# A four-layer graph network: the node phases between the edge loops rewritten as chunks of two blocks that can run inside the loops

## The chip, the cores and the metric

One core of a Trainium2 chip. The metric is the device time of one execution in microseconds, as the median of several; the time of the kernel before is 5867.7 us.

## What is computed

A graph of 6250 nodes with 128 features and 106250 edges, sorted by target. Four layers follow each other, each added to its input and layer-normalized:

```python
def layernorm(x): return (x - mean(x)) / sqrt(var(x) + 1e-5)

# layer 0: attention with 4 heads
p = x @ W_proj                                    # (N, 4, 32)
s = leaky_relu(src_score[src] + tgt_score[dst], 0.2)
w = exp(s - max(s));  att = w / (segment_sum(w, dst)[dst] + 1e-16)
x = layernorm(x + segment_sum(p[src] * att, dst) + bias)
# layer 1: messages and a self term
agg = segment_sum(x[src] @ W_msg.T, dst) / max(deg, 1)
h = relu(x @ W_self.T + b_self + agg)
x = layernorm(x + (layernorm(h) * gamma + beta))
# layer 2: attention whose softmax runs over the edges of each SOURCE
e = leaky_relu((x @ w_i)[dst] + (x @ w_j)[src], 0.01)
alpha = segment_softmax(e, src)
x = layernorm(x + relu(segment_sum(alpha * x[src], dst)))
# layer 3: one of 4 relations per edge, maximum per target
msg = x[src] @ weight[r] + bias[r]                # r = the edge's type
x = layernorm(x + (x @ weight[4] + bias[4] + segment_max(msg, dst)))
```

## The kernel before

**Tiling.** Nodes lie in 49 blocks of 128 (6272 with padding). Edges lie in tiles of 128; 8 tiles make a group, there are 104 groups, and a turn of an edge loop does RING = 4 groups, so there are 26 turns (LAPS). The lists are laid out for TG = 7 times GP = 16, that is 112 groups; the last eight hold only padding edges whose target is far beyond the last node. Because edges are sorted by target, the targets of a group span fewer than W = 96 nodes; `gmin` holds each group's first node (its base), capped at 6272 - 96 = 6176.

**Stages.** The program is a list of stages, each a block that all engines enter and leave together:

```python
for stage in (edge_lists, table0, exact0, edges0, close0, open1, edges1, close1, open2, exact2, edges2v_wide,
              edges2v_near, table2, edges2, close2, open3, edges3, take_maxima, exact3, finish):
```

`exact0`, `exact3` and `edges2v_wide` are branches for other inputs that do nothing here. An edge loop (`edges0` to `edges3`) takes for each tile the 128 source rows from a table in HBM with one indirect DMA on the GpSimd queue (L480, four groups ahead), makes weights on VectorE and ScalarE, a 0/1 matrix of targets on VectorE, and sums by target in a matmul on TensorE; the result is added to columns of ACC, features on partitions and nodes along the free axis. `edges2v_near` sums the exponentials of layer 2 by source.

**Node phases.** After a loop come two stages over the nodes. Both go in NODE_TURNS = 7 turns of two halves, four blocks and three, with two sets of buffers, so that one half's transposes run under the other's arithmetic.
- `close0` (L1616): ScalarE copies the sums and their denominators (L1650, L1651), TensorE turns them (L1662, L1663), VectorE divides, adds bias and x (L1688 to L1694) and takes moments (L1596, L1600, L1602). `open1`: one square root for all nodes, then per half normalization on VectorE, a transpose, the self term's matmul (L1771) and its bias as a matmul of one row (L1772), a store of the rows to table 1.
- `close1`: the message matmul (L1830), then both normalizations' steps on VectorE (L1845 to L1863, moments). `open2`: rows, scores, their three bfloat16 parts. `exact2` makes a store for the wide branch. `table2` multiplies the rows by the reciprocal sums and stores them with two score columns.
- `close2`, then `open3`: rows and the five relation matmuls (L2118 for four of them, L2119 for the fifth and L2120 for its bias), additions on VectorE (L2088), and stores to table 3.
- `take_maxima`: 49 gathers of the running maxima. `finish`: mixing, moments, one root, scaling, and one store of everything.

A guard value (the largest weight possible) and a scan over 6272 nodes on one partition (L744), which turns the counts of edges into the place of each node's last edge, stand at the end of `edges0`.

Of the kernel before, what the change touches and what calls it, by code (L numbers as in the profile page):

```python
# [7 lines left out]
BF = mybir.dt.bfloat16  # L8
# [7 lines left out]
P = 128  # L16
# [14 lines left out]
LAPS = K // (U * RING)  # L31
AHEAD = U * RING
# [9 lines left out]
SPREAD = 60.0  # L42
NODE_TURNS = 7
# [5 lines left out]
class Chain:  # L49
# [5 lines left out]
    def step(self, ins):  # L55
        self.n += 1
        ins.then_inc(self.sem, 1)
        self.eng.wait_ge(self.sem, self.start + self.n)

# [11 lines left out]
def build(nc, x, xT, src, dst, etype, w_proj, a_src, a_tgt, bias0, w_msgT, w_selfT, b_self,  # L71
# [3 lines left out]
    with ctx:  # L75
# [20 lines left out]
        CUMD = dram("edges_up_to", (NP,))  # L96
# [3 lines left out]
        T2 = dram("table2", (NP, D + 2))  # L100
# [7 lines left out]
        DEN = XBUF[0:DR, :]  # L108
# [3 lines left out]
        AGG = BIG[:, 2 * WIDE:2 * WIDE + NP].rearrange("p (b f) -> p b f", f=D)  # L112
        OLO = BIG[:, 3 * WIDE:3 * WIDE + U * P].rearrange("p (u n) -> p u n", u=U)
        IDX3 = BIG[:, 4 * WIDE - KP:4 * WIDE].bitcast(I32)
        LO = BIG[:, 3 * WIDE + 4096:3 * WIDE + 4096 + KP]
        HI = BIG[:, 3 * WIDE + 4096 + KP:3 * WIDE + 4096 + 2 * KP]
# [14 lines left out]
        FLAG = sb("FLAG", [P, 4], I32)  # L131
# [21 lines left out]
        SEL = sb("SEL", [P, 2, U, W])  # L153
        PROD = sb("PROD", [P, 2 * KP])
# [20 lines left out]
        IOTAP = PS[7][:, 0:W]  # L175
# [25 lines left out]
        def edge_lists():  # L201
# [11 lines left out]
            bm = sb("bm", [P, TG])  # L213
            NPAD = KP * P - E
# [10 lines left out]
            with nc.Block() as block:  # L225
# [30 lines left out]
                @block.gpsimd  # L256
                def _(pool):
                    g.memset(far, FAR)
                    g.memset(neg[:], -1)
                    g.memset(zero, 0)  # L260
                    g.drain().then_inc(pads, 1)
                    g.iota(IOTA[:], [[1, P]], base=0, channel_multiplier=0,
                           allow_small_or_imprecise_dtypes=True)
                    g.iota(ipart, [[1, 1]], base=0, channel_multiplier=1,
                           allow_small_or_imprecise_dtypes=True)
                    g.iota(PART[:], [[1, 1]], base=0, channel_multiplier=1,
                           allow_small_or_imprecise_dtypes=True)
                    g.drain().then_inc(iotas, 1)
                    pool.wait_ge(red_in, 1)
                    g.partition_all_reduce(SC[:, 4:6], SC[:, 2:4], P, RMAX).then_inc(red_out, 1)  # L270

                @block.vector
                def _(dve):
# [5 lines left out]
                    v.tensor_scalar(IDENT[:], IOTA[:], ipart, None, ALU.is_equal).then_inc(ident_ready, 1)  # L279
                    dve.wait_ge(rows_in, 64)  # L280
# [14 lines left out]
                    dve.sem_inc(base_ready, 1)  # L295
                    ch.step(v.tensor_copy(gexp[:].rearrange("g (i u) -> g i u", u=U), per(gmin[:], U)))
# [30 lines left out]
                    ch.step(v.tensor_scalar(SC[:, 5:6], SC[:, 5:6], 0.0, None, ALU.is_gt))  # L327
                    ch.step(v.tensor_copy(FLAG[:, 0:2], SC[:, 4:6]))
# [21 lines left out]
        def table0():  # L350
# [8 lines left out]
            with nc.Block() as block:  # L359
# [53 lines left out]
                def _(dve):  # L413
# [43 lines left out]
                    ch.step(v.tensor_tensor(SC[:, 1:2], SC[:, 10:11], SC[:, 11:12], ALU.add))  # L457
                    ch.step(v.tensor_tensor(SC[:, 1:2], SC[:, 1:2], SC[:, 0:1], ALU.add))
                    is_wide(ch, SC[:, 1:2], FLAG[:, 2:3])
                    ch.step(v.scalar_tensor_tensor(SHIFT0[:], SC[:, 0:1], SLOPE0, SC[:, 0:1], ALU.mult, ALU.max))  # L460
                    ch.step(v.tensor_scalar(NSHIFT0[:], SHIFT0[:], -1.0, None, ALU.mult))

# [62 lines left out]
        def add_window(dve, w, q, sum_chain, before, den_chain=None):  # L525
# [3 lines left out]
            if den_chain is not None:  # L529
                dve.wait_ge(den_chain, before)  # L530
                v.tensor_tensor(DEN[:, ds(w, W)], DEN[:, ds(w, W)], PS[2 + q][0:DR, 0:W],
                                ALU.add).then_inc(den_chain, 1)


# [29 lines left out]
        def keep_loading(sp, reg, pss, table, n, placed_rows, terms, row_in, win_in):  # L564

            sp.wait_ge(placed_rows, ahead(pss, 0, 0) + 2)
            sp.wait_ge(terms, ahead(pss, 0, 0) + 2)
            load_windows(sp, reg, 0, 0, table, n, row_in, win_in)
            with sp.Fori(0, LAPS) as turn:
                for b in range(RING):  # L570
                    at = sp.snap(turn * RING + (b + 1), min_val=1, max_val=GROUPS)
                    sp.wait_ge(placed_rows, ahead(pss, turn, b) + 2)
                    sp.wait_ge(terms, ahead(pss, turn, b) + 2)
                    pass_wait(sp)
                    load_windows(sp, reg, at, (b + 1) % 2, table, n, row_in, win_in)

# [6 lines left out]
        def node_terms(q, n):  # L583

            for u in range(U):
                last = t.matmul(PS[4 + q][:, u * 3 * n:(u + 1) * 3 * n], SELT[:, q, u * P:(u + 1) * P],
# [3 lines left out]

        def take_terms(to, q, n):

            return v.tensor_reduce(to, PS[4 + q][:, 0:U * 3 * n].rearrange("p (u r h) -> p u h r", r=3, h=n),
                                   AXX, ALU.add)


        def edges0():
# [4 lines left out]
            red_in, red_out, guard_in, guard_out = sem("e0_red_in"), sem("e0_red_out"), sem("e0_gin"), sem("e0_gout")  # L602
            gathered = [sem(f"e0_gathered{b}") for b in range(RING)]
            cum_ready, cum_out = sem("e0_cum"), sem("e0_cumout")
# [3 lines left out]
            CUM = BIG[0:1, 3 * WIDE:3 * WIDE + NP]  # L608
            WEP = PS[6][:, 0:2 * U * H].rearrange("p (q u h) -> p q u h", q=2, u=U)
            STEPS = 9  # L610
            with nc.Block() as block:
                @block.sync
                def _(sp):
                    reg = sp.alloc_register("e0_sp_base")
                    with sp.Fori(0, passes(sp)) as pss:
                        store_places(sp, placed, pss, row_out)
                        keep_loading(sp, reg, pss, T0W, 3 * H, hot, terms, row_in, win_in)
                    sp.wait_ge(cum_ready, 1)
                    sp.dma_start(CUMD.unsqueeze(0), CUM).then_inc(cum_out, 16)
                    sp.wait_ge(cum_out, 16)  # L620

                @block.scalar
                def _(act):
                    first_indices(SRC, ic_ready)
                    with act.Fori(0, passes(act)) as pss:
                        with act.Fori(0, LAPS) as turn:
                            for b in range(RING):
                                i, q = number(pss, turn, b), b % 2
                                act.wait_ge(z_ready, i + 2)
                                a.activation(WEP[:, q], ZL[:, q], ACT.Exp, bias=NSHIFT0[:]).then_inc(w_ready, 1)  # L630
                                act.wait_ge(made, i + 1)
                                act.wait_ge(pe_done, i + 1)
                                a.copy(SELB[:, q], SEL[:, q]).then_inc(copied, 1)
                                next_indices(act, SRC, pss, turn, b, rows_used, ic_ready)
                    act.wait_ge(guard_in, 1)
                    a.activation(SC[:, 3:4], SC[:, 2:3], ACT.Exp, bias=NSHIFT0[:]).then_inc(guard_out, 1)

                @block.gpsimd
                def _(pool):
                    gather_rows(pool, T0, D + H, ic_ready, opened, gathered, rows_used, 0)  # L640
                    pool.wait_ge(red_in, 1)
                    g.partition_all_reduce(SC[:, 1:2], SC[:, 0:1], P, RMAX).then_inc(red_out, 1)

                @block.tensor
                def _(pe):

                    t.matmul(PS[1][:, 0:W], ZERO[:, 0:P], ZERO[:, 0:W], start=True, stop=True)
                    t.matmul(PS[3][0:DR, 0:W], ZERO[:, 0:DR], ZERO[:, 0:W], start=True,
                             stop=True).then_inc(pe_done, 2)
                    pe.sem_inc(terms, 2)  # L650
                    with pe.Fori(0, passes(pe)) as pss:
# [4 lines left out]
                        with pe.Fori(0, LAPS) as turn:  # L656
                            for b in range(RING):
                                i, q = number(pss, turn, b), b % 2
                                pe.wait_ge(hot, ahead(pss, turn, b) + 4)
                                pe.wait_ge(win_in[1 - q], loads_of(pss, turn, b + 1) * 16)  # L660
                                pe.wait_ge(z_ready, i + 1)
                                node_terms(1 - q, H).then_inc(terms, 1)
                                pe.wait_ge(sel_ready, i + 1)
                                pe.wait_ge(added, i + 1)
                                for u in range(U):
                                    t.matmul(PS[q][:, 0:W], GW[:, q, u, :], SEL[:, q, u, :], start=u == 0, stop=u == U - 1)  # L666
                                pe.wait_ge(copied, i + 1)
                                pe.wait_ge(parts, i + 1)
                                for u in range(U):
                                    last = t.matmul(PS[2 + q][0:DR, 0:W], WE3[:, q, u, :], SELB[:, q, u, :],  # L670
                                                    start=u == 0, stop=u == U - 1)
                                last.then_inc(pe_done, 1)

                @block.vector
                def _(dve):
                    regs = [dve.alloc_register(f"e0_base{q}") for q in range(2)]
                    v.memset(ACC[:], 0.0).then_inc(acc_chain, 1)
                    v.memset(DEN[:], 0.0).then_inc(den_chain, 1)
                    v.memset(SHIFT[:], 0.0)
                    v.memset(WE3[:], 1.0)  # L680
# [5 lines left out]
                    dve.sem_inc(z_ready, 1)  # L686
                    dve.reg_load([regs[1]], BASE[0:1, 0:1])
                    np_ = passes(dve)
                    with dve.Fori(0, np_) as pss:
# [6 lines left out]
                        with dve.Fori(0, LAPS) as turn:  # L696
                            for b in range(RING):
                                i, q = number(pss, turn, b), b % 2
                                k = tiles_of(dve, turn, b)
                                cg = Chain(dve, chain, i * STEPS)  # L700
                                window_of(dve, regs[q], turn, b)
# [1519 lines left out]
```

## Time and profile before

| | us |
|---|---|
| median of 3 runs | 5867.7 (5866.6 to 5868.91) |
| profiled execution, its time | 5856.07 |
| profiled execution, its span | 5854.2 |
| mean granted clock of TensorE, share of 2.4 GHz | 0.529 |
| PE busy | 2647.3 (45%) |
| VectorE busy | 2087.1 (36%) |
| ScalarE busy | 578.1 (10%) |
| GpSimd busy | 3359.7 (57%) |

PE is TensorE's matmuls and PEld its weight loads, DVE is VectorE, ACT ScalarE, POOL GpSimd, SP SyncE. Each stage is followed by a barrier, so the stages can be told apart by time, and a stretch of the trace is one stage. PEclk 0.50 is 1.2 GHz.

### The profile page before, as it was taken

The page shows a single profiled execution, that of the slowest core. Times are in us where ns is not written, and L with a number is a line of the kernel's source. Part 1 is how long each engine was busy: PE and PEld are TensorE (multiplying, and loading weights), DVE is VectorE, ACT ScalarE, POOL GpSimd, SP SyncE. Part 2 cuts the span into 40 slices and gives each one's busy share as a digit, 9 for nine tenths or more (in the row PEclk, how much of TensorE's full clock was granted, in tenths as well). Part 3 has the DMA queues.
Part 4 walks back from the last instruction along what each step waited for, and adds up shares of the span by engine and source line. Part 5 has one row for each costly group of instructions (what it writes and reads, how often), then busy time and mean ns, then how long its engine had stood idle before and what let it go on. Part 6 is the DMA issues. An engine that isn't in the chain of part 4 may idle for free. (4 is left out here: it accounts for less than half of the span.)

```text
span 5854.2 us, 64028 instructions
## 1 busy us (share of the span) xinstructions
PE 2647.3 (45%) x16227; PEld 2398.6 (41%) x16227; DVE 2087.1 (36%) x5384; ACT 578.1 (10%) x1463; POOL 3359.7 (57%) x3551
## 2 busy tenths in 40 slices
PE   3444444445333333336999433343337533333320
PEld 3444444424333333226999333333333333333320
DVE  3544444452111111355666433333341222222224
ACT  1111111110000000001222000000000011111110
POOL 1777777704777777401222477777740377777761
PEclk6555555555555555555555555555555555655555
DMA  3333333311222222113222233333321255555541
GB/s 80 81 74 74 73 74 74 72 36 40 53 53 52 52 52 53 30 0 68 84 85 85 74 73 72 73 72 73 73 49 51 81 131 131 132 131 131 133 113 35
DMA packets 412469, 435.39 MB, mean 74 GB/s; under 512 B 131660, under 2 KB 300961, under 8 KB 412273
## 3 DMA queue, kind: packets, MB, share of 16 engines
q0 software_dynamic: 108064, 224.09, 16.7%
q1 hardware_dynamic: 304374, 210.99, 13.5%
q14 instruction: 23, 0.19, 0.0%
q8 instruction: 8, 0.13, 0.0%
HBM read 351.93 MB, written 84.13 MB: 74 GB/s over the span
## 5 line engine op out<-in xcount | busy, mean ns | idle before, releaser
L480 POOL DMA_INDIRECT G<-table,IC x3328 | 3149.7, 946 | 1109.4 <-issue 1041.0
L789 PE MATMUL PS<-SEL,G 128*128 128x96 f32 x1664 | 384.7, 426 | 662.1 <-DMA G<-table,IC 648.0
L1426 PE MATMUL PS<-SEL,G 128*128 128x96 f32 x1664 | 387.1, 427 | 625.1 <-DVE SEL L1469 625.1
L789 PEld LDWEIGHTS PS<-SEL,G 128*128 128x128 f32 x1664 | 362.7, 330 | 684.2 <-issue 669.8
L666 PE MATMUL PS<-SEL,GW 128*128 128x96 f32 x1664 | 387.8, 428 | 530.5 <-DVEq L720 530.5
L1426 PEld LDWEIGHTS PS<-SEL,G 128*128 128x128 f32 x1664 | 362.8, 330 | 633.2 <-DVE SEL L1469 473.7
L666 PEld LDWEIGHTS PS<-SEL,GW 128*128 128x128 f32 x1664 | 362.7, 330 | 540.1 <-DVEq L720 540.1
L1583 DVE TENSOR_TENSOR_SCAN GW<-BIG,GW,PS 128x512 f32<-128x512 bf16 x208 | 266.3, 1280 | 779.2 <-PE PS L1558 747.0
L1558 PE MATMUL PS<-IDENT,G 128*128 128x128 f32 x832 | 204.6, 427 | 676.3 <-DMA G<-table,IC 676.3
L1558 PEld LDWEIGHTS PS<-IDENT,G 128*128 128x128 f32 x832 | 163.1, 223 | 714.6 <-DMA G<-table,IC 526.5
L1255 POOL TENSOR_TENSOR GW<-BIG,WE 128x392 f32<-128x392 f32 x104 | 121.5, 1169 | 514.4 <-ACT WE L1242 433.4
L528 DVE TENSOR_TENSOR BIG<-BIG,PS 128x96 f32 x315 | 79.6, 253 | 902.0 <-PE PS L789 853.4
L1260 PE MATMUL PS<-GW,G 128*128 128x49 f32 x1680 | 377.3, 412 | 6.0 <-POOL GW L1255 6.0
L1260 PEld LDWEIGHTS PS<-GW,G 128*128 128x128 f32 x1680 | 371.2, 333 | 6.2 <-issue 6.2
L513 DVE TENSOR_TENSOR SEL<-PS,REL 128x768 f32<-128x768 f32 x312 | 296.2, 949 | 55.7 <-issue 54.7
L1462 DVE TENSOR_TENSOR Z<-Z,G 128x8 f32<-128x8 f32 x104 | 18.2, 175 | 612.9 <-DMA G<-table,IC 612.8
L580 DVE TENSOR_SCALAR SELT<-ROWS,PART 96x1024 bf16<-96x1024 bf16 x314 | 171.0, 545 | 106.6 <-issue 83.9
L1545 PE MATMUL PS<-IDENT,GW 128*128 128x128 f32 x840 | 195.8, 413 | 1.4 <-DVEq L1587 1.4
L1545 PEld LDWEIGHTS PS<-IDENT,GW 128*128 128x128 f32 x840 | 178.9, 228 | 1.7 <-DVEq L1587 1.7
L2099 POOL COPY XBUF<-G 128x512 f32 (+1 forms) x14 | 7.8, 560 | 268.5 <-DVE G L2083 268.5
L709 DVE TENSOR_TENSOR Z<-Z,G 128x32 f32<-128x32 f32 x104 | 20.2, 194 | 328.5 <-DMA G<-table,IC 328.1
L715 DVE TENSOR_TENSOR GW<-G,PS 128x1024 f32<-128x1024 f32 x104 | 127.0, 1221 | 26.3 <-ACT PS L630 26.0
(302 smaller groups left out, 3464.5 us busy)
## 6 DMA issues: line engine op xcount, KB each, us to landing
ROWS<-edge_places SPq DMA_DIRECT2D x314, 192.0 KB, 2.9
running_max<-BIG SPq DMA_DIRECT2D x105, 512.0 KB
G<-table,IC POOLq DMA_INDIRECT x3328, 2.5
G<-source_in_block SPq DMA_DIRECT2D x105, 256.0 KB
BIG<-run_mask SPq DMA_DIRECT2D x104, 256.0 KB, 4.6
table<-BIG SPq DMA_DIRECT2D x28, 256.0 KB
table<-BIG SPq DMA_DIRECT2D x28, 192.0 KB, 2.3
WIN<-target_terms SPq DMA_DIRECT2D x209, 0.6 KB, 2.2
```

The lines of the kernel that those rows point to most:

```text
L480: pool.indirect_dma_start(out=G[:, b, u, 0:width], out_offset=None, in_=table, in_offset=bass.IndirectOffsetOnAxis(ap=IC[:, b * U + u:b * ...
L513: return v.tensor_tensor(SEL[:, q], times(IOTAP, U), per(REL[:, ds(k, U)], W), ALU.is_equal)
L580: return v.tensor_scalar(SELT[:, q, :], ROWS[:, q, :], PART[0:W, 0:1], None, ALU.is_equal)
L666: t.matmul(PS[q][:, 0:W], GW[:, q, u, :], SEL[:, q, u, :], start=u == 0, stop=u == U - 1)
L715: cg.step(v.tensor_tensor(GW[:, q].rearrange("p u (h f) -> p u h f", h=H), G[:, b, :, 0:D].rearrange("p u (h f) -> p u h f", h=H), per(WEP ...
L789: last = t.matmul(PS[q][:, 0:W], G[:, b, u, 0:D], SEL[:, q, u, :], start=u == 0, stop=u == U - 1)
L1255: g.tensor_tensor(HOTW[:, q], BLOCK[:, q], per(WE[:, q, :, 0], NB), ALU.mult).then_inc(hot_ready, 1)
L1260: last = t.matmul(PS[0][:, 0:NB], PLACE[:, q, u, :], HOTW[:, q, u, :], start=False, stop=False)
L1426: last = t.matmul(PS[q][:, 0:W], G[:, b, u, 0:D], SEL[:, q, u, :], start=u == 0, stop=u == U - 1)
L1545: last = t.transpose(PS[4 + 2 * q + u // 4][:, (u % 4) * P:(u % 4 + 1) * P], RM[:, q, u * P:(u + 1) * P], IDENT[:])
L1558: last = t.transpose(PS[2 * q + u // 4][:, (u % 4) * P:(u % 4 + 1) * P], G[:, b, u, 0:D], IDENT[:])
L1583: v.tensor_tensor_scan(RM[:, q, h * 512:(h + 1) * 512], MB[:, q, h * 512:(h + 1) * 512], PS[2 * q + h][:], before, ALU.min, ALU.max).then_ ...
```

## The change

1. Loops. `edges0`, `edges1` and `edges2` do 3 turns (FIRST) as before. Then, by a flag read on each engine, either 23 turns (CHUNKS) that each end with all node steps of one chunk of two blocks (turn - 3), or 23 plain turns.
2. New stages `again0`, `again1`, `again2` do those 23 chunks in a loop of their own when the flag is set, and nothing else. `rest0`, `rest1`, `rest2` do the last three blocks. The node steps (functions `copy_sums` to `store_rows3`) are the same in all of these places and use single buffers (NSA, NYS, NSX, NST). Moments, root and scaling are done per chunk; the scaled rows are written by ScalarE.
3. The flag: `FLAG[:, 4]` is 1 when a group's base lies below what the chunks of its turn may already have taken; `FLAG[:, 5]` also when the spread of layer 0's scores is over 19.
4. The scan and the store of counts go; `rest0` gets the counts with two matmuls. The self terms' biases are added by VectorE, not by a matmul. The rows of table 1 are stored from ScalarE's queue.
5. `table2` gives way to `store_sums`, which writes only the reciprocal of each source's sum as one column of table 2 (4 bytes a node); the rows are stored by the chunks. The numerators of layer 2's weights are kept from `edges2v_near` in NUM (one more 128x8 addition a group, which waits for the previous group's exponential), so `edges2` needs no terms of the target nodes. The store of `exact2` is made only for the wide branch.
6. `take_maxima` and `finish` become one stage: 13 parts of four blocks, each with its own root and scaling (on ScalarE) and its own store, behind the gathers.

```diff
-        for stage in (edge_lists, table0, exact0, edges0, close0, open1, edges1, close1, open2, exact2, edges2v_wide,
-                      edges2v_near, table2, edges2, close2, open3, edges3, take_maxima, exact3, finish):
+        for stage in (edge_lists, table0, exact0, edges0, again0, rest0, edges1, again1, rest1, exact2, edges2v_wide,
+                      edges2v_near, store_sums, edges2, again2, rest2, edges3, exact3, finish):
```

The flag, in `edge_lists` (`order` covers all 7 x 16 groups):

```diff
+                    g.iota(order_i[:], [[1, GP]], base=1, channel_multiplier=GP)
...
+                    v.memset(SC[:, 4:5], -1.0)
+                    ch.step(v.tensor_scalar(order_i[:], order_i[:], 2, None, ALU.logical_shift_right))
+                    ch.step(v.tensor_copy(order[:], order_i[:]))
+                    ch.step(v.tensor_scalar(order[:], order[:], float(2 * P), -4.0 * P, ALU.mult, ALU.add))
...
                     ch.step(v.tensor_scalar(gmin[:], gmin[:], float(NP - W), None, ALU.min))
+                    ch.step(v.tensor_tensor(order[:], order[:], gmin[:], ALU.subtract))
+                    ch.step(v.tensor_reduce(SC[0:TG, 4:5], order[:], AXX, ALU.max))
...
+                    v.tensor_scalar(SC[:, 8:9], SC[:, 5:6], float(W), None, ALU.is_ge)
+                    ch.step(v.tensor_scalar(SC[:, 6:8], SC[:, 6:8], 0.0, None, ALU.is_gt))
+                    ch.step(v.tensor_tensor(SC[:, 7:8], SC[:, 7:8], SC[:, 8:9], ALU.max))
+                    v.tensor_copy(FLAG[:, 4:5], SC[:, 7:8])
```

(SC[:, 7] there is the maximum of SC[:, 4] over the partitions.) The chunk loops of `again0`, by engine:

```diff
+                        with act.Fori(0, CHUNKS) as n:
+                            blk = n * 2
+                            copy_sums(act, S, n, blk, 2, True)
+                            root(act, S, n + 1, 2)
+                            write_rows(act, S, n, blk, 2, X, True)
+                            store_rows1(act, S, blk, 2)
+                            copy_turned(act, S, n, 2)
+                            keep_self(act, S, n, blk, 2)
...
+                        with pe.Fori(0, CHUNKS) as n:
+                            turn_sums(pe, S, n, 2, True)
+                            turn_rows(pe, S, n, 2)
+                            self_term(pe, S, n, 2)
...
+                        with dve.Fori(0, CHUNKS) as n:
+                            mix_neighbours(dve, S, n, n * 2, 2)
+                            scales(dve, S, n + 1, n, 2)
```

`again1` has copy_sums, root twice, write_rows, copy_turned on ScalarE; messages, turn_rows, scores on TensorE; mix_messages, scales, keep_scores on VectorE. `again2` has copy_sums, root, write_rows, copy_turned; turn_sums, turn_rows, relations; mix_weighted, scales, keep_relations. Three of the steps:

```diff
+        def write_rows(act, S, n, blk, nb, to, stored):
+            act.wait_ge(S.scaled, n + 1)
+            act.wait_ge(S.rows_turned, n + 1)
+            if stored:
+                act.wait_ge(S.stored, n * 16 + 16)
+            for j in range(nb):
+                ins = a.activation(NSX[:, j * P:(j + 1) * P], NYS[:, j * P:(j + 1) * P], ACT.Identity,
+                                   bias=SM[:, 0, j, 3:4], scale=SM[:, 0, j, 2:3])
+            ins.then_inc(S.rows_ready, 1)
+            act.wait_ge(S.rows_ready, n + 2)
+            a.copy(to[:, ds(blk, nb), :], rows(NSX, nb))
...
+        def turn_rows(pe, S, n, nb):
+            pe.wait_ge(S.rows_ready, n + 2)
+            pe.wait_ge(S.copied, n + 1)
+            for j in range(nb):
+                last = t.transpose(PS[6][:, j * P:(j + 1) * P], NSX[:, j * P:(j + 1) * P], IDENT[:])
+            last.then_inc(S.rows_turned, 1)
...
+        def self_term(pe, S, n, nb):
+            pe.wait_ge(S.copied, n + 2)
+            pe.wait_ge(S.kept, n + 1)
+            for j in range(nb):
+                last = t.matmul(PS[7][:, j * P:(j + 1) * P], NST[:, j * P:(j + 1) * P], NW[:, D:2 * D],
+                                start=True, stop=True)
+            last.then_inc(S.multiplied, 1)
```

## Rows read from the trace of the kernel before

**Rows 1.** Stretches: us, busy us and count of PE, PEld, DVE, ACT, POOL; PEclk, DMA, GB/s.
```profile
120.00:1183.40 1063.40, 496.22 (x3340) 452.86 (x3340) 525.02 (x1577) 129.23 (x313) 788.95 (x832) 0.54 0.32 73
1183.40:1199.80 16.40, 0.00 (x0) 0.00 (x0) 13.71 (x5) 0.29 (x1) 0.37 (x1) 0.50 0.00 2
1199.80:1277.50 77.70, 30.63 (x98) 17.55 (x98) 55.59 (x211) 14.32 (x28) 0.00 (x0) 0.50 0.15 42
1277.50:1379.00 101.50, 85.69 (x247) 57.95 (x247) 19.46 (x36) 16.72 (x31) 7.96 (x14) 0.50 0.14 33
2426.50:2563.50 137.00, 25.09 (x98) 21.87 (x98) 103.21 (x336) 4.22 (x14) 7.91 (x14) 0.51 0.01 2
2563.50:2657.00 93.50, 35.23 (x147) 29.53 (x147) 23.81 (x50) 11.42 (x43) 8.77 (x15) 0.50 0.39 1
2657.00:3254.00 597.00, 572.25 (x5844) 571.60 (x5844) 403.20 (x1268) 165.06 (x338) 121.54 (x104) 0.50 0.28 81
3254.00:3287.00 33.00, 0.00 (x0) 0.00 (x0) 9.73 (x28) 0.00 (x1) 0.00 (x0) 0.50 0.34 99
4342.00:4385.00 43.00, 13.51 (x49) 8.66 (x49) 26.79 (x126) 7.80 (x14) 0.00 (x0) 0.50 0.00 0
4385.00:4625.00 240.00, 169.56 (x343) 90.46 (x343) 47.77 (x80) 16.51 (x30) 7.83 (x14) 0.50 0.20 58
5678.00:5751.00 73.00, 0.00 (x0) 0.00 (x0) 0.00 (x0) 0.00 (x0) 46.23 (x49) 0.50 0.19 51
5751.00:5854.20 103.20, 0.00 (x0) 0.00 (x0) 62.69 (x185) 0.34 (x1) 0.00 (x0) 0.50 0.11 31
```

**Rows 2.** Groups: busy us, mean ns, idle before it and its releaser.
```profile
L480 POOL DMA_INDIRECT G<-table,IC x3328 | 3149.7, 946 | 1109.4 <-issue 1041.0
...
L1238 ACT ACT_TABLE_LOAD x26 | 33.4, 1283 | 156.2 <-PE PS L1295 156.2
```

**Rows 3.** Timeline of close0: start us, us, engine, line; four blocks, then three.
```profile
1203.95 0.62 ACT L1650 COPY G<-BIG 128x512 f32 x1 [1.89 <-PE PS L1663]
1203.97 0.16 DVE L1684 COPY DEG<-PS 128x4 f32 x1 [2.84 <-PE PS L1663]
...
1209.09 0.17 DVE L1602 COPY MV<-SM 128x8 f32 x1
...
1209.50 0.16 DVE L1684 COPY DEG<-PS 128x3 f32 x1 [0.24 <-DVE MV L1602]
...
1213.83 0.16 DVE L1602 COPY MV<-SM 128x6 f32 x1
```

**Rows 4.** Timeline of open1: the self term's matmul of one block.
```profile
1311.78 0.80 PE L1771 MATMUL PS<-GW,G 128*128 128x128 f32 x2 [0.67 <-ACT G L1784]
```

**Rows 5.** Timeline of close1 on DVE: three blocks, then four, first and last step.
```profile
2444.35 0.56 DVE L1845 TENSOR_TENSOR G<-PS,RDEG 128x384 f32<-128x384 f32 x1 [0.24 <-DVE MV L1602]
...
2452.21 0.16 DVE L1602 COPY MV<-SM 128x6 f32 x1
...
2453.00 0.69 DVE L1845 TENSOR_TENSOR G<-PS,RDEG 128x512 f32<-128x512 f32 x1 [0.63 <-DVE MV L1602]
...
2462.39 0.17 DVE L1602 COPY MV<-SM 128x8 f32 x1
```

**Rows 6.** Timeline of open3: additions of four blocks; one block's relations to its bias.
```profile
4440.15 2.48 DVE L2088 TENSOR_TENSOR BIG<-PS,PROD 128x512 f32<-128x512 f32 x4 [14.75 <-PE PS L2120]
...
4445.38 2.07 PE L2118 MATMUL PS<-GW,G 128*128 128x512 f32 x2 [0.64 <-ACT G L2132]
...
4447.81 0.58 PE L2120 MATMUL PS<-PROD,ONE 1*128 1x128 f32 x1
```

**Rows 7.** DMA issues: KB, median us to landing.
```profile
target_terms<-GW SPq DMA_DIRECT2D x1, 36.8 KB, 18.1
```

**Rows 8.** Timeline of the end: the last gather of maxima, the last store.
```profile
5741.59 0.94 POOL L2143 DMA_INDIRECT BIG<-running_max,ENDI  x1 [0.30 <-issue]
...
5840.08 8.93 SPq L2187 DMA_DIRECT2D out<-XBUF  x1
```

More of the change, by code:

```diff
@@ L562, in loads_of @@
             return pss * (GROUPS // 2 + 1 - b % 2) + turn * 2 + b // 2 + 1
[L564 to L575, printed above, removed]
         def place_rows(dve, q, count, row_in):
@@ L624, in _ @@
                     first_indices(SRC, ic_ready)
+                    start_acts(act, S)
+                    act.sem_inc(S.kept, 1)
+                    act.sem_inc(S.stored, 16)
                     with act.Fori(0, passes(act)) as pss:
-                        with act.Fori(0, LAPS) as turn:
+                        with act.Fori(0, FIRST) as turn:
                             for b in range(RING):
[L628 to L634, printed above, removed]
@@ L638, in _ @@
+                        with act.If(out_of_order(act, 5)):
+                            with act.Fori(FIRST, LAPS) as turn:
+                                for b in range(RING):
+                                    act_group(act, pss, turn, b)
                 @block.gpsimd
@@ L655, in _ @@
                         node_terms(0, H).then_inc(terms, 1)
-                        with pe.Fori(0, LAPS) as turn:
+                        with pe.Fori(0, FIRST) as turn:
                             for b in range(RING):
[L658 to L672, printed above, removed]
@@ L2137, in take_maxima, with finish @@
-        def take_maxima():
-            got = sem("f_got")
+        def finish():
+            got = [sem(f"f_got{c}") for c in range(-(-NB // 4))]
+            chain, root_in, root_out, scaled = sem("f_chain"), sem("f_rin"), sem("f_rout"), sem("f_scaled")
+            inverted, written, stored = sem("f_inverted"), sem("f_written"), sem("f_stored")
+            MO = GF[:, 0:NB * 8].rearrange("p (b f) -> p b f", f=8)
+            B6 = GF[:, NB * 8:NB * 14].rearrange("p (b f) -> p b f", f=6)
+            parts = [(c, c * 4, min(NB, c * 4 + 4)) for c in range(len(got))]
@@ L2183, in _ @@
+                    act.wait_ge(scaled, len(parts))
+                    _, p0, p1 = parts[-1]
+                    for blk in range(p0, p1):
+                        ins = a.activation(X[:, blk, :], X[:, blk, :], ACT.Identity, bias=MO[:, blk, 3:4],
+                                           scale=MO[:, blk, 2:3])
+                    ins.then_inc(written, 1)
                 @block.sync
                 def _(sp):
-                    sp.wait_ge(more, 4 * NODE_TURNS)
-                    sp.dma_start(out[0:(NB - 1) * P].rearrange("(b p) f -> p b f", p=P), X[:, 0:NB - 1, :]).then_inc(stored, 16)
```

1630 lines of the change are left out of this document (923 added, 707 removed).

## The prediction

> **What bounds the kernel now.** Read the table of stages first [rows 1]: one row for each stretch that the change touches, with what each engine did in it. In the edge loop (120 to 1183.4 us) POOL is busy 789 of 1063 us in 832 gathers, PE 496, DVE 525. The line groups [rows 2] say why POOL sets the pace though it isn't full: 3328 gathers of 946 ns with 1041 us of "issue" idle before them, so (3149.7 + 1041.0) / 3328 = 1.26 us each, 10 us a group, 40 us a turn of four groups, with nothing else that it waits for. Three of the four edge loops last about 1050 us for that reason; no other engine is above half. Between the loops POOL does nearly nothing and the nodes are worked on alone: 16.4 + 77.7 + 101.5 = 195.6 us, then 137.0 + 93.5 = 230.5, then 43.0 + 240.0 = 283.0, and at the end 73.0 + 103.2 = 176.2. Those 885 us are what could go under the gathers. The granted clock is 0.50 in all of them, the 1.2 GHz level, so I cost PE there at its rows as they stand.
>
> **Does the node work get under the gathers at all?** That is decided on the chip by a flag, so this comes before any price. The new code compares, for group g, 256*((g+1)>>2) - 512 with the group's first node (its base) and sets the flag when the former is larger anywhere. For real groups (0 to 103) the bases of these inputs stay at least 32 above it. But the comparison runs over all 7 x 16 = 112 slots, and slots 104 to 111 hold only padding, whose base is capped at 6272 - 96 = 6176. For g = 107 the left side is 27*256 - 512 = 6400, for g = 111 it is 28*256 - 512 = 6656: the maximum is +480, for any input. So the flag is always 1, also the second one, which takes the larger of it and another. Every edge loop takes its plain branch, and the node work runs in the new stages again0, again1 and again2: 23 chunks of two blocks, one chunk's steps after another, with single buffers, where the code before did halves of four and three blocks with two buffers. The rest of the change (rest stages, the pipelined finish) is done either way.
>
> **Cost of a chunk.** Every engine does chunk n's steps in program order and each step waits for the one before it on another engine, so the price is a chain, not a busiest engine.
> - again0. ACT copies the sums, twice: 0.62 for 512 columns [rows 3], some 0.4 for 256, 0.8. PE turns them: 30.63/49 = 0.63 per block [rows 1], 1.25. DVE mixes and takes moments: four blocks took 1203.97 to 1209.09 = 5.12, three 1209.50 to 1213.83 = 4.33 [rows 3], so two 5.12 - 2*0.79 = 3.5. Root on ACT, reciprocal and product on DVE 0.9. Two scaled writes on ACT 0.6. PE turns the rows 0.9, ACT copies them 0.4, PE multiplies 2*0.80 [rows 4], say 1.5 as they overlap at the ends, ACT keeps the result 0.4; some eight hand-overs at 0.1. Sum 11.1.
> - ACT's table loads. A loop that enters with one set and leaves with another reloads in every turn: 26 loads in 26 turns, 1283 ns each [rows 2]. The guard's exponential comes before this loop, a root is in it, copies are in between: I take two loads a turn on the chain, 2.6. So 13.7, times 23 = 315.
> - again1. DVE: four blocks 2453.00 to 2462.39 = 9.39, three 2444.35 to 2452.21 = 7.86 [rows 5], two 6.3, plus the self term's bias, now an addition, 0.5; root 0.9, writes 0.6, transposes 0.9, copy 0.4, scores 0.75, keeping the scores 1.0, hand-overs 1.2. 12.6, no load (roots only); times 23 = 290.
> - again2. DVE 1.4, root 0.9, writes 0.6, transposes 0.9, copy 0.4, relations from 4445.38 to 4447.81 = 2.43 a block without the bias matmul [rows 6], 4.9, the additions on DVE (2.48 for four [rows 6]) 1.3 + 0.5, hand-overs 0.7, one load in the open 1.3. 12.9; times 23 = 297.
> The stores (on ACT's queue in again0, on SP's in the others) land behind the next chunk; nothing waits for them but the last.
>
> **The sum, stretch by stretch.**
> - First stretch: 315, guard 2, two stages' ends and entries 7, the last store 2.5, rest0 with three blocks 16.5: 343 against 195.6, +147. The 13.7 us scan on one partition [rows 1] is gone, and is in this difference.
> - Second: 290, rest1 with its reductions 23, ends, entries and two skipped stages 8.5, the last store 2.5: 324 against 230.5, +94. What goes: the small store of the score parts, 18.1 us alone at the end [rows 7], now with the chunks, and a store of some 20 us that only the exact branch needs (the last part of the 93.5).
> - Third: 297, rest2 22, ends 4: 323 against 283.0, +40.
> - Attention sums (2657 to 3254): each group's addition now waits for the previous exponential; I estimate 78 of the 104 at 0.1 (one hand-over) and 26, one a turn, with the table load before that exponential, at up to 0.75. +20, between 0 (PE, busy 572 of 597 [rows 1], hides it) and 30.
> - Table 2 (33.0): the rows are now stored earlier and only the reciprocal column is written here, 6272 pieces like the store that took 18.1 [rows 7], with 4 for the stage's ends. About 22: -11. The numerator kept from the attention sums takes a little off DVE in the third loop, which like the others runs behind the gathers: 0; its tail -1.
> - List building: five small DVE steps more, +2.
> - Finish: the gathers run as before, 1.25 us each to 5741.59 [rows 8]. All but the last part's mixing, roots, scaling and stores lie behind them; a part of four costs DVE three passes of 0.69 [rows 5], moments of 1.3 and gaps, some 4.6 us against 5.0 of gathers, so it just keeps up. After the last gather: the gather itself and its landing 3, one block's steps on DVE and ACT 3, and a small store, 8.6, where the old one with 3 MB ahead of it took 5854.2 - 5840.08 = 14.1 [rows 8]. 14.6 us in all, where it was 5854.2 - 5741.6 = 112.6. -98, and if the parts pile up -90.
> Sum: 147 + 94 + 40 + 20 - 11 - 1 + 2 - 98 = +193. Span 5854.2 + 193 = 6047. The profiled run took 5856.07, 1.9 more than its span, and the median of the runs shown is 11.6 above it: 6047 + 1.9 + 11.6 = 6061.
>
> Of this 902 us are the 69 chunks; 1 us in each is 69 us in the end. That is the error that matters.
>
> **A rule against the row.** The row shows 1283 ns for a table load, and on either side of it no further time that I can tell apart, because ACT had been waiting for PE there [rows 2]. The Trainium skill ("ScalarE: Activation LUTs", "What ACT_TABLE_LOAD costs") agrees on the 1283 and adds a drain of some 1380 ns for each switch to another set. By it the 69 loads that I put on the chain (two in again0, one in again2) would cost an estimated 95 us more and the time would be 6156. Its section on table sets also advises to do one set's work together, which speaks against a root beside exponentials in every turn.
>
> **Rivals.**
> 1. Each switch of table stalls ACT longer than the load alone (a root issued behind a load waits as long again). 69 switches by 1.3 give +90: 6150. For: every load in the trace lies where ACT was idle, so a stall would not show. Chance 0.14.
> 2. The compiler needs no load in those loops, or they fall where ACT waits anyway: 69*1.283 = -88: 5973. Chance 0.08.
> 3. The other side: the serial chunks cost no more per block than the double-buffered halves did. Then two blocks are 2*(77.7 + 101.5)/49 = 7.3, 2*(137.0 + 93.5)/49 = 9.4 and 2*283/49 = 11.6 us, 23*28.3 = 651 instead of 902, and the time is 5810. It decides from 10.3 us a chunk down (13.1 - 193/69). Against: a chunk's own dependencies already fill more than that, and overlap between chunks is limited to a tail (single buffers). Chance 0.03.
> 4. The change does what it says (the flag is 0, should I have misread the padding's bases). Then of the stretches about 27, 36 and 32 us are left: -169, -195, -251; with +20, -11, -98 and the rest that is -703, less what the edge loops lose. A chunk of 13 us a turn beside 20 us of DVE and 19 of PE stays under the 40 us of gathers; where not, +60 over a loop. 5165 to 5225. Chance 0.04: the arithmetic depends on no data.
> Another case with a smaller gain than all of these is left at 0.03, slower.
>
> **How the numbers follow.** The forecast, serial chunks with the loads, has 0.68: 6061. Its own range is half a microsecond a chunk and the small terms, 6010 to 6110. The range goes out to rivals 1 and 2 on either side, 5965 to 6155; it leaves out the fast cases, 0.07, and tails. A difference of 0.2% (12 us) is about what a measurement of this kernel tells from none. Faster 0.07, same 0.02, slower 0.91.
>
> **What the profile after would show.** The edge loops as long as now (1045 to 1065 us), the same 26 turns without node instructions among the gathers. After each of the first three a stretch of 290 to 315 us in which all engines but one are idle at any time, 23 equal cycles of 13.7, 12.6 and 12.9 us, with loads of ACT's table in the first and third. The out stores begin between the last gathers and the span ends within 20 us of them. I am wrong at the root if node instructions stand inside the gather loops (rival 4), and in size if the cycle is off by over 0.7 us.

## The result and the profile after

The changed kernel takes 5937.3 us (5935.4 to 5939.1, 6 runs) against 5867.2 for the kernel before in the same session: ratio 1.0118, interval 1.0105 to 1.0131. It is slower, as forecast, but by 70 us where 193 were forecast, and 5937 lies below the range that began at 5965. The profiled span is 5927.4 us, 73.2 more than before.

The stretches that answer to [rows 1], from the table of stages of the changed kernel (columns as there): first loop, again0 with rest0, again1 with rest1, attention sums, store_sums, third loop, again2 with rest2, the end.

```profile
130.00:1188.40 1058.40, 496.84 (x3340) 453.14 (x3340) 526.46 (x1579) 162.50 (x339) 790.51 (x832) 0.59 0.32 73
1188.40:1483.60 295.20, 80.05 (x251) 48.85 (x251) 77.29 (x328) 137.08 (x244) 0.38 (x2) 0.50 0.08 22
...
2531.00:2888.00 357.00, 69.58 (x271) 52.47 (x271) 176.14 (x685) 64.42 (x169) 0.38 (x1) 0.50 0.05 12
2888.00:3464.50 576.50, 570.56 (x5818) 570.08 (x5818) 448.48 (x1352) 165.02 (x338) 89.65 (x104) 0.50 0.29 82
3464.50:3480.60 16.10, 0.71 (x2) 0.50 (x2) 1.62 (x3) 1.50 (x2) 0.00 (x0) 0.50 0.55 21
3480.60:4528.50 1047.90, 387.84 (x1664) 362.75 (x1664) 233.62 (x423) 53.88 (x130) 785.46 (x832) 0.50 0.24 53
4528.50:4797.00 268.50, 125.40 (x294) 63.97 (x294) 74.14 (x244) 119.05 (x194) 0.00 (x0) 0.65 0.17 48
...
5852.00:5927.40 75.40, 0.00 (x0) 0.00 (x0) 44.36 (x163) 23.47 (x62) 47.45 (x49) 0.50 0.31 85
```

In the first loop PE has the same 3340 matmuls as before and POOL the same 832 gathers: no node work in it. In the third POOL has its 832 gathers too, and PE has 1664 matmuls, two a gather, where it had 2506, since `edges2` no longer needs the terms of the target nodes; so no node work there either. The third loop before:

```profile
3287.00:4342.00 1055.00, 408.30 (x2506) 398.66 (x2506) 354.75 (x949) 41.36 (x210) 789.77 (x832) 0.51 0.32 72
```

The node work stands in the 295 us behind the first loop, the 357 behind the second and the 269 behind the third, in each of which no engine is busy for half the time. So the flag is set.

Starts of gathers are the sharpest marks in both traces. From the last gather of one loop to the first of the next, in us, with the experiments that follow:

| from the last gather to the next first | before | after | difference | forecast | 1: clamp | 2: one set | 4: threes |
|---|---|---|---|---|---|---|---|
| first loop to second | 208.2 | 308.6 | +100.4 | +147 | 41.2 | 279.7 | 259.2 |
| second to attention sums (first exponential) | 261.6 | 371.2 | +109.6 | +94 | 83.6 | 369.7 | 315.5 |
| attention sums (first to last exponential) | 567.3 | 566.7 | -0.6 | +20 | 566.9 | 566.8 | 567.0 |
| last exponential to third loop | 42.2 | 21.6 | -20.5 | -11 | 19.8 | 20.1 | 20.0 |
| third loop to fourth | 296.4 | 278.9 | -17.5 | +39 | 49.8 | 278.8 | 252.2 |
| fourth loop's last gather to the end | 189.0 | 92.8 | -96.2 | -98 | 96.8 | 94.0 | 95.9 |
| four loops' gathers together | 4158.9 | 4155.5 | -3.4 | 0 | 4175.7 | 4154.8 | 4162.7 |

With 1.5 us at the start that is +73. The end came out as forecast. Its last gather and its last store, which answer to [rows 8]:

```profile
5914.30 0.94 POOL L2439 DMA_INDIRECT BIG<-running_max,ENDI  x1 [0.30 <-issue]
...
5923.16 0.41 SPq L2500 DMA_DIRECT2D out<-XBUF  x1
```

5927.4 - 5914.3 = 13.1 us after the last gather, 14.6 in the forecast, 112.6 before.

The cycles of the three chunk loops are 11.9 us (22 cycles in 262.7), 13.0 and 10.2, where the forecast had 13.7, 12.6 and 12.9. A cycle of again0 on ACT (timeline):

```profile
1202.65 0.37 ACT L785 COPY BIG<-PS 128x256 f32 x1 [1.40 <-PE PS L778]
1203.16 1.28 ACT L673 ACT_TABLE_LOAD   x1
1204.46 0.40 ACT L673 COPY BIG<-BIG 128x256 f32 x1
1204.77 0.40 ACT L675 COPY BIG<-BIG 13x256 f32 x1
1205.18 1.28 ACT L703 ACT_TABLE_LOAD   x1
1210.27 0.30 ACT L703 ACTIVATE SM<-SM,EPS 128x2 f32<-128x2 f32 x1 [3.80 <-DVEq L766]
...
1214.61 0.37 ACT L785 COPY BIG<-PS 128x256 f32 x1 [1.41 <-PE PS L778]
1215.12 1.28 ACT L673 ACT_TABLE_LOAD   x1
```

Two loads a cycle, as forecast. The first delays the copy of the sums, on which all else in the chunk waits. The second runs from 1205.18 to 1206.46, and the root that needs it starts at 1210.27, after 3.8 us of waiting for DVE: it costs nothing. In again2 (timeline of two chunks, on DVE, ACT and PE) both are covered:

```profile
4541.86 1.29 DVE L886 TENSOR_TENSOR BIG<-PS,BIG 128x512 f32<-128x512 f32 x2 [6.88 <-PE PS L877]
...
4547.81 1.28 ACT L673 ACT_TABLE_LOAD   x1
...
4549.52 1.28 ACT L703 ACT_TABLE_LOAD   x1
...
4551.84 0.50 PE L877 MATMUL PS<-BIG 128*128 128x128 f32 x2
...
4552.48 1.29 DVE L886 TENSOR_TENSOR BIG<-PS,BIG 128x512 f32<-128x512 f32 x2 [6.76 <-PE PS L877]
```

Both loads and the next copy of sums end before PE is through with this chunk's relations at 4552.3. The cycle here is 4552.48 - 4541.86 = 10.6; later ones settle at 10.2.

### The profile page after: what moved, and what is told of

It is laid out like the page before. It is cut to its first block and busy times, and to the rows that moved or that the text cites. A ratio compares the mean times of both kernels' runs of the same rounds, so it can differ in the third digit from the quotient of the medians.

```text
span 5927.4 us, 61630 instructions
## 1 busy us (share of the span) xinstructions
PE 2540.8 (43%) x15195; PEld 2300.4 (39%) x15195; DVE 2021.3 (34%) x5318; ACT 897.5 (15%) x1917; POOL 3293.6 (56%) x3496
## 3 DMA queue, kind: packets, MB, share of 16 engines
q1 hardware_dynamic: 268050, 186.77, 11.7%
## 5 line engine op out<-in xcount | busy, mean ns | idle before, releaser
L1962 POOL TENSOR_TENSOR GW<-BIG,WE 128x392 f32<-128x392 f32 x104 | 89.6, 862 | 513.0 <-ACT WE L1949 471.0
L1967 PEld LDWEIGHTS PS<-GW,G 128*128 128x128 f32 x1680 | 371.2, 333 | 5.5 <-issue 5.4
L2185 DVE TENSOR_TENSOR PS<-BIG,G 128x8 f32<-128x8 f32 x104 | 18.8, 180 | 791.7 <-DMA G<-table,IC 791.7
L731 PE MATMUL PS<-IDENT,BIG 128*128 128x128 f32 x147 | 50.2, 447 | 476.1 <-ACT BIG L720 476.1
L731 PEld LDWEIGHTS PS<-IDENT,BIG 128*128 128x128 f32 x147 | 21.4, 204 | 491.7 <-ACT BIG L720 491.7
L1279 ACT COPY IC<-SRC 128x8 int32 x104 | 20.5, 197 | 1026.8 <-PE PS L1317 1026.8
```

What stands on the lines that cost most here:

```text
L731: last = t.transpose(PS[6][:, j * P:(j + 1) * P], NSX[:, j * P:(j + 1) * P], IDENT[:])
L1962: g.tensor_tensor(HOTW[:, q], BLOCK[:, q], per(WE[:, q, :, 0], NB), ALU.mult).then_inc(hot_ready, 1)
L1967: last = t.matmul(PS[0][:, 0:NB], PLACE[:, q, u, :], HOTW[:, q, u, :], start=False, stop=False)
```

## The experiments

All are timed beside the kernel before, which took 5862.3 us beside experiments 1 to 4 and 5858.4 beside 5 to 8. Where an experiment is compared with the changed kernel or with another experiment, each is first taken against the kernel before beside it.

**1. The flag's padding slots.** The changed kernel with

```diff
                     ch.step(v.tensor_scalar(order[:], order[:], float(2 * P), -4.0 * P, ALU.mult, ALU.add))
+                    ch.step(v.tensor_scalar(order[:], order[:], float(NP - W), None, ALU.min))
```

> The changed kernel with one more step in the flag: the left side is capped at 6176 as the bases are, so the eight padding slots give 0 and not +480, and the real groups' -32 stands. Theory A (the padding slots alone set the flag, and a chunk fits under the gathers): node instructions stand in the edge loops, the stretch from the first loop's last addition to the second's first gather falls from 297 to about 27 us, the other two from 360 to about 60 and from 269 to about 32, and the time is about 5937 - 810 = 5130 us. Theory B (chunks at the end of a turn hold up the loop's own steps on the same engines, so the gathers wait): the loops grow by up to the 10 to 13 us of a chunk in each of 23 turns, 230 to 300 us each, and the time is anywhere from 5130 up to about 5900. Theory C (something else sets the flag): no change, 5940.

Measured: 5168.8 us (5166.4 to 5170.1), ratio to before 0.8817 (0.8802 to 0.8831). Theory A. The first and third stretches fall to 41.2 and 49.8 us, the second to 83.6. That is 764 us less than the changed kernel, where 810 were expected. Of the 46 us missing, 20 are the gathers of the first two loops, which take that much longer than in the changed kernel, some 23 lie in the three stretches and 4 behind the fourth loop. The last turn's chunk is in each of the three stretches, which I had left out (13.8 us in the first, part of it under the end of the last group). One chunk at the end of a turn of the first loop, on ACT (timeline):

```profile
1024.38 0.40 ACT L674 COPY BIG<-BIG 128x256 f32 x1
...
1025.10 1.28 ACT L704 ACT_TABLE_LOAD   x1
...
1037.84 0.37 ACT L786 COPY BIG<-PS 128x256 f32 x1 [1.40 <-PE PS L779]
1038.24 1.28 ACT L940 ACT_TABLE_LOAD   x1
```

The chunk takes 13.8 us of the turn (1024.38 to 1038.21). ACT works on no edge group in it; DVE and PE finish the group before in its first 2 and 4 us, and DVE starts the next one in its last 1.4. POOL gathers on through it, at 1.25 us each, and afterwards the groups are done in 6.6 us each until they have caught up with gathers that take 10. The two loops' gathers grow by only 9.5 and 11.5 us over before, the third's not at all.

**2. Table loads.** The changed kernel with, ahead of the chunk loops of again0 and again2,

```diff
+                        a.activation(SC[:, 12:13], EPS[:], ACT.Sqrt)
                         with act.Fori(0, CHUNKS) as n:
```

> The changed kernel with one square root on a single column ahead of the chunk loops of again0 and again2, so that the loop is entered with the set it leaves with. Theory A (one load of 1283 ns in each of again0's cycles delays the next copy of sums, the second and both of again2's lie under TensorE's and VectorE's work): again0's cycle falls from 11.9 to about 10.7 us, 23 x 1.28 = 29 us less, again2's stays at 10.1, time about 5908. Theory B (both loads of both loops are on the chain, as I had for again0): 69 to 92 loads x 1.28 = 90 to 118 us less, 5820 to 5850. Theory C (a switch costs 2.7 us and not 1.3): at least 60 us less from again0 alone. Theory D (loads stay where they are): no change.

Measured: 5902.5 us (5895.8 to 5907.9), ratio to before 1.0071 (1.0054 to 1.0087). The loads in both loops are gone; ACT in again0 (timeline):

```profile
1209.34 0.37 ACT L785 COPY BIG<-PS 128x256 f32 x1 [1.41 <-PE PS L778]
1209.87 0.40 ACT L673 COPY BIG<-BIG 128x256 f32 x1 [0.15 <-issue]
1210.18 0.40 ACT L675 COPY BIG<-BIG 13x256 f32 x1
1215.67 0.30 ACT L703 ACTIVATE SM<-SM,EPS 128x2 f32<-128x2 f32 x1 [5.10 <-DVEq L766]
```

The first stretch fell by 28.9 us, which is 23 x 1.26, and the third by 0.1. Theory A in both: 46 loads taken out of again2 gave nothing, 46 out of again0 gave 23 times one load. again0's cycle is 10.65 us now and was 11.94. Theory C is refuted with it, since each switch on the chain cost the load's 1.28 and no more.

**3. The end alone.** The kernel before with `exact3` and `finish` of the changed kernel in place of `take_maxima`, `exact3` and `finish`.

> The kernel before with the changed end alone: gathers of maxima, mixing, moments, roots, scaling and stores in 13 parts. Theory A: the end is worth by itself what it is in the changed kernel, 172.5 - 74.2 = 98 us: 5769 us. Rival: part of the 98 is owed to another part of the change, then the time is between 5769 and 5867.

Measured: 5767.4 us (5763.8 to 5771.9), ratio 0.9840 (0.9823 to 0.9856): -95 us. The end is worth by itself what the forecast gave it. So the rest of the change costs 70 + 95 = 165 us.

**4. Chunks of three.** again0, again1 and again2 with 15 chunks of three blocks and one of one, for example

```diff
-                        with act.Fori(0, CHUNKS) as n:
+                        with act.Fori(0, 15) as n:
+                            acts(n, n * 3, 3)
+                        acts(15, 45, 1)
```

> The changed kernel with chunks of three blocks in again0, again1 and again2 (15 of three and one of one, for 23 of two). Theory A (a chunk is a chain with a large fixed part: hand-overs, small instructions, roots, loads): a third block adds about 2.7, 2.6 and 3.5 us to cycles of 11.9, 13.0 and 10.1; the three loops take about 228, 244 and 212 us instead of 275, 299 and 232, time about 5937 - 122 = 5815. Theory B (the cost goes with the blocks, an engine is the bound): no change, 5937.

Measured: 5802.3 us (5800.5 to 5803.5), ratio 0.9895 (0.9879 to 0.9912), -130 us against the changed kernel. By stretch -49.4, -55.7 and -26.7 against -47, -55 and -20 expected. again0's cycle on ACT (timeline) is 14.6 us:

```profile
1212.46 0.30 ACT L703 ACTIVATE SM<-SM,EPS 128x3 f32<-128x3 f32 x1 [5.10 <-DVEq L766]
...
1227.09 0.30 ACT L703 ACTIVATE SM<-SM,EPS 128x3 f32<-128x3 f32 x1 [5.11 <-DVEq L766]
```

From 11.94 and 14.61: a block costs 2.7, and 6.6 of the 11.9 come with the chunk whatever its size. again1 goes from 13.0 to 15.8 us and again2 from 10.2 to 13.65, so there 7.4 and 3.4 come with the chunk: in again2 most of the cycle goes with the blocks. This is the serial chain; with one more block a chunk the kernel is already faster than before, by 60 us; but the new end alone gives 95, so the rest of the change still costs 35.

**5. The bias as a matmul, in the kernel before.** The third stretch is the one in which single-buffered chunks of two turned out cheaper than the old halves, so I looked into the old ones.

```diff
-                                t.matmul(o, blkT, WS[:, R * D:(R + 1) * D], start=True, stop=False)
-                                last = t.matmul(o, ONE[0:1, :], WB[0:1, R * D:(R + 1) * D], start=False, stop=True)
+                                last = t.matmul(o, blkT, WS[:, R * D:(R + 1) * D], start=True, stop=True)
...
+                            v.tensor_tensor(HS[:, ds(blk, nb), :], rows(PS[6 + b], nb),
+                                            times(WB[:, R * D:(R + 1) * D], nb), ALU.add).then_inc(hs_done, 1)
```

> The kernel before with one change in open3: the bias of relation 5 is added by VectorE, which takes over ScalarE's copy of that result, and the matmul with one row (L2120) is gone. Theory A (open3's halves are a chain in spite of their two buffers, since the four PSUM banks of the relations are single, and TensorE's part is wholly on it): L2120's two records a block took about 1.0 of 3.46 us a block, VectorE's 0.65 us addition a half comes in its place at most: 49 x 1.0 - 14 x 0.7 = about -40 us, 5825 us; so the old form's 283 us for two blocks' 11.6 us was bias and chain, and the new chunk's 10.2 us is not cheaper by overlap. Theory B (double buffering hides it): no change, 5864.

Measured: 5796.7 us (5794.3 to 5798.5), ratio 0.9893 (0.9877 to 0.9910). The stretch fell from 296.4 to 234.1 us, 62 and not 40. The cause of the other 22 is in the relations of one half, the 512-column matmuls of four blocks (timeline):

```profile
4445.75 2.07 PE L2120 MATMUL PS<-GW,G 128*128 128x512 f32 x2 [0.76 <-ACT G L2133]
...
4448.04 1.63 PE L2120 MATMUL PS<-GW,G 128*128 128x512 f32 x2
...
4449.73 1.02 PE L2120 MATMUL PS<-GW,G 128*128 128x512 f32 x2
...
4450.81 1.02 PE L2120 MATMUL PS<-GW,G 128*128 128x512 f32 x2
```

The pair takes 2.07 us at first and 1.02 from the third block on: the granted clock went to the 2.4 GHz level. In the kernel before all are at 2.07 or 2.08.

**6. How much room the loops have.** Experiment 1 with, after each chunk of the first two loops,

```diff
+                                fill = Chain(dve, filled, n * 6)
+                                for _ in range(6):
+                                    fill.step(v.memset(NUM, 0.0))
```

> The kernel of the first experiment (node work in the loops) with six memsets of 128 x 840 in a chain on VectorE, about 5.5 us, after each chunk of the first two loops. Theory A (the loops have room only as long as the chunk plus four groups stay under 40 us of gathers: the first has 13.8 + 4 x 6.6 with some 4 us idle a turn, the second 13 + 4 x 4 with over 10): the first loop's gathers grow by about 1.5 x 23 = 35 us (20 to 60), the second's by none, time about 5169 + 35 = 5204. Theory B (four groups of buffers absorb it in both): 5169. Theory C (VectorE's time stands on the path of each turn): 2 x 23 x 5.5 = 250 us more.

Measured: 5182.6 us (5180.7 to 5185.2), 18 us more than experiment 1 (17 by the profiled spans). A memset is 0.76 us and they come every 1.0, so 6 us a turn:

```profile
1005.78 0.76 DVE L1109 MEMSET BIG<- 128x840 f32 x1
1006.78 0.76 DVE L1109 MEMSET BIG<- 128x840 f32 x1 [0.24 <-DVE BIG L1109]
```

46 x 6 = 276 us of VectorE's time in its program order cost 17. In neither loop did the gathers grow (1047.2 and 1045.4 us, for 1050.8 and 1049.7 in experiment 1). The first loop's last gather came 21 us farther from the next loop's first (62.1 for 41.2), which is the last filler and a lag of 15 us that had built up behind the four buffered groups. The last gather and the last group's exponential:

```profile
1179.14 0.94 POOL L528 DMA_INDIRECT G<-table,IC  x1 [0.30 <-issue]
...
1198.02 0.29 ACT L941 ACTIVATE PS<-ZL,NSHIFT 128x32 f32<-128x32 f32 x1 [4.52 <-DVE ZL L1045]
```

That is 18.9 us, against 4.5 in experiment 1; while the lag grew, most turns took 41.3 us, 1.3 more than 32 gathers. Behind the second loop the distance to the first exponential grew by 3. Theory A had the mechanism, but put it into the gathers, 35 us, where it shows as a lag behind them, 15 us; theory B is true of the gathers alone. Theory C is refuted.

**7 and 8. What keeps the clock down.** Experiment 5 with a matmul of zeros put back where the bias had been, once on 128 rows and once on one:

```diff
+                                t.matmul(o, blkT, WS[:, R * D:(R + 1) * D], start=True, stop=False)
+                                last = t.matmul(o, ZERO[:], ZERO[:, 0:D], start=False, stop=True)
```

The other has `ZERO[0:1, :], ZERO[0:1, 0:D]`.

> The previous experiment on the kernel before (bias of relation 5 by VectorE) with a matmul put back in place of the bias matmul: zeros on all 128 rows, 128 columns, added to the same sum, so with no effect on it. The open3 of that experiment took 234 us between gathers against 296 with the one-row matmul, and in it the granted clock rose to the 2.4 GHz level some 4 us into each burst of relations (second pair of halves 1.0 us where 2.07 before). Theory A (the one row is what holds the clock at the lower level): with 128 rows the clock rises as without, the stretch takes 234 + 49 x 0.4 to 0.7 = 254 to 270 us. Theory B (a third matmul of any kind keeps it low): clock 0.50 in the stretch and 296 us, as with one row.

> The same with zeros on one row and 128 columns. Theory A (one row keeps the granted clock at the lower level): clock 0.50 in the stretch, about 290 to 296 us. Theory B (what held it was anything else, as the data or ScalarE's copy): the clock rises and the stretch is as in its neighbour.

Measured: with 128 rows 5805.2 us (5803.4 to 5811.3), ratio 0.9908 (0.9891 to 0.9924), stretch 242.3 us; with one row 5865.9 (5864.9 to 5867.3), ratio 1.0013 (1.0003 to 1.0022), stretch 303.6. The same 160 us (4390 to 4550) in the table of stages, in order: the kernel before, experiments 5, 7 and 8; the third number from the end of a row is the granted clock.

```profile
4390.00:4550.00 160.00, 117.67 (x239) 62.94 (x239) 31.64 (x52) 10.16 (x19) 5.59 (x10) 0.50 0.19 55
```
```profile
4390.00:4550.00 160.00, 93.03 (x230) 49.87 (x230) 50.77 (x86) 7.38 (x15) 7.33 (x13) 0.71 0.26 76
```
```profile
4390.00:4550.00 160.00, 93.27 (x294) 55.30 (x294) 48.98 (x89) 8.01 (x14) 6.75 (x12) 0.75 0.25 71
```
```profile
4390.00:4550.00 160.00, 110.67 (x224) 59.06 (x224) 37.13 (x63) 5.20 (x11) 5.09 (x9) 0.50 0.18 54
```

Same count of matmuls a block, same data, same result: one row among the others leaves the clock at 0.50, 128 rows let it rise to a mean of 0.75. Theory A of both, though not in size: 242.3 lies below its 254 to 270, and 303.6 above its 290 to 296. Experiments 5 and 8 differ in nothing but the one-row matmul, which costs 303.6 - 234.1 = 69 us; 61 of them are gone when the same matmul has 128 rows.

## Why the prediction was right and wrong

The step that failed is the price of the chunks: 902 us for the 69, which took 807. The terms that were too large in it are the loads put on the chain in again0 and again2 and the relations of again2; beside them stands the wait put into the attention sums.

**The flag: right.** Experiment 1 shows it alone: the cap that makes the eight padding slots harmless, and 764 us are gone from the changed kernel. Rival 4 had 5165 to 5225 for that case; it is 5169. The change as it was meant would be 12% faster than before, and what was measured is its fallback.

**again0: the term that was mis-sized is the loads.** "Two loads a turn on the chain, 2.6": two there are, but only one on the chain, 1.26 by experiment 2. That is 30 of the 47 us; the rest of the chain was 0.5 a chunk cheaper than summed, 11 us, and some 6 lie outside the cycles and were not followed up. (The 13.7 us that the forecast gave to the scan are all of VectorE's work in that stretch of [rows 1].) A load runs when ACT comes to it, not when its function is due, and ACT comes to the root's load 5 us before DVE is ready. The step to take was to lay each load on the timeline of ACT, as was done for the copies.

**again1: nearly right**, 13.0 for 12.6. The stretch is 16 us over forecast, 9 of them by this; the other 7 lie in the stages around the chunks, and why is open.

**again2: the largest miss**, 12.9 for 10.2, 62 us of chunks, and 57 in the stretch. The load that was to be in the open (1.3) is not: experiment 2 changed nothing there. The rest is that relations were taken at two times 2.43, both at 1.2 GHz [rows 6], where first start to hand-over is 4.8 in the first chunk and 4.3 in a later one, with the mean granted clock at 0.65 in the stretch; and DVE's additions, moments and the hand-overs came to 0.7 less than summed. I read the clock of a phase with one-row matmuls in it and carried it to one without. Experiments 7 and 8 show that this does not carry over, for the old phase; in again2 itself the part of the clock is read from the trace and was not tried. The later chunk, its two blocks' 512-column matmuls and the hand-over (timeline):

```profile
4610.04 2.07 PE L876 MATMUL PS<-BIG 128*128 128x512 f32 x2 [0.46 <-ACT BIG L738]
...
4612.34 1.61 PE L876 MATMUL PS<-BIG 128*128 128x512 f32 x2
...
4614.31 1.29 DVE L886 TENSOR_TENSOR BIG<-PS,BIG 128x512 f32<-128x512 f32 x2 [6.38 <-PE PS L877]
```

**Double buffers.** The forecast's words had the old halves profit from them, and rival 3 priced the chunks by the old cost per two blocks, 7.3, 9.4 and 11.6. Measured 11.9, 13.0 and 10.2: the chunks lose 4.6 and 3.6 us in the first two stretches and win 1.4 in the third. That win is owed to the old bias and not to the chunks: without it the old form takes 234.1 us for the stretch (experiment 5), 45 less than the chunks' 278.9. In the old form PE did wait for DVE between its halves, in spite of two buffers (3.83 us ahead of 4443.84); that the relations' four single PSUM banks are the reason is read from the code and was not tried:

```profile
4443.84 0.90 PE L2111 MATMUL PS<-IDENT,G 128*128 128x128 f32 x3 [3.83 <-DVE G L2083]
```

**Attention sums: +20 was wrong, it is 0.** The bound given from below was the right one: PE is busy 571 of 577 us, and the added wait lies in front of an addition on DVE. That PE does not wait for this addition soon is argued, no run takes it out. POOL's product there even fell to 862 ns from 1169 without moving anything.

**The end -96 for -98; loops unchanged; list building +1.5 for +2:** as forecast or near it. store_sums gained 20 where 11 were forecast: its stage took 16.1 us, where 22 had been put from the one store that took 18.1.

**Rivals 1 and 2.** Both spoke of the table loads. Rival 1 (a stall beyond the load) is refuted: the copy starts 0.02 us behind the load, at 1204.46 after 1203.16 + 1.28, and a load taken off the chain gives 1.26. The drain of some 1380 ns that the Trainium skill ("ScalarE: Activation LUTs", "What ACT_TABLE_LOAD costs") adds to each switch is not in this trace. Rival 2 (the loads fall where ACT waits anyway) was true of three loads in four, and its 5973 was nearer than the forecast.

All in all the larger errors of the terms had one sign; the second stretch (16 us) and the end (2) went the other way. A sum of many links on a chain, each rounded up, with a range of 1 us a chunk on 69 chunks, was centred too high: the chunks took 69 x 11.7 = 807 us and not 902.

## What to carry to other kernels

When a change has a fallback, compute its condition for these inputs, padding included, before costing the path that it was written for; a capped value compared with an uncapped one is the place to look. Steps put at the end of a turn cost little as long as turn and steps together stay near the turn of the engine that sets the pace and the buffers between them hold the pause: here 13.8 us of chunk and 4 x 6.6 of groups in a turn of 40, with four groups of buffers, lengthened the loop by 9.5 us in 26 turns. When a serial chunk can't be hidden, make it larger: 6.6 of 11.9 us did not depend on its size in again0, though only 3.4 of 10.2 in again2.

## What the runs showed of the hardware

- A matmul on one row among matmuls on 128 rows kept the granted clock of TensorE at 0.50, the 1.2 GHz level, through a phase in which it otherwise rose to 0.71 and 0.75 in the mean: 303.6 us against 242.3 with equal counts. The one-row matmul cost 69 us for 49 blocks (experiments 5 and 8), 1.42 us each, of which its own time, 0.72 from start to start, is half. Taking the bias out of the kernel before, with an addition on VectorE in place of ScalarE's copy, gave 62.
- ScalarE's table loads were placed before a plain copy at the head of the loop body and again before the root, 48 of each at 1283 ns in the changed kernel, and one activation of the loop's own set ahead of the loop took away the loads inside it:

```profile
L673 ACT ACT_TABLE_LOAD x48 | 61.6, 1283 | 17.1 <-PEq L2509 10.5 <-PEq L662 2.3 <-ACTq L1208 1.1
L703 ACT ACT_TABLE_LOAD x48 | 61.6, 1283 | 0.8
```
